# State space stage: four output buffers, a bfloat16 bias, another order of loads, matrices, turns and residuals

**Trace summary.** How to read it: one execution, slowest core, us unless ns; L and a number is a source line. 1 busy time by engine, 2 the same in 40 slices (tenths; PEclk the granted TensorE clock), 3 DMA queues, 4 the chain that set the end, 5 groups by cost and what they waited for, 6 DMA issues and landing times. The chain is left out here.

```text
span 1124.4 us, 26105 instructions
## 1 busy us (share of the span) xinstructions
PE 952.0 (85%) x8765; PEld 614.2 (55%) x8765; DVE 822.1 (73%) x2063; ACT 700.1 (62%) x1459; POOL 471.8 (42%) x539
## 2 busy tenths in 40 slices
PE   4675799999999999998787899994966768999994
PEld 2342333334343333343455687784755557999991
DVE  5888989999999999986676555555696874644444
ACT  3696277778788877776465566673702656666660
POOL 5807222223322111222557745562403176776442
PEclk9886599999999999997888999996978767999996
DMA  7235202111111100001211322547266233332216
GB/s 212 80 111 190 100 30 74 42 40 40 47 50 51 47 31 30 3 9 32 60 61 53 92 80 74 169 124 250 62 160 171 57 104 93 83 105 76 63 56 232
DMA packets 102426, 96.85 MB, mean 86 GB/s; under 512 B 15181, under 2 KB 85672, under 8 KB 102296
## 3 DMA queue, kind: packets, MB, share of 16 engines
q1 hardware_dynamic: 88048, 75.13, 23.1%
q0 software_dynamic: 8640, 17.84, 4.6%
q10 hardware_dynamic: 5608, 2.21, 0.7%
HBM read 60.05 MB, written 34.82 MB: 84 GB/s over the span
## 5 line engine op out<-in xcount | busy, mean ns | idle before, releaser
L598 DVE TENSOR_REDUCE part<-sps 128x2 f32<-128x1024 f32 (+2 forms) x307 | 327.4, 1113 | 25.4 <-PE sps L586 15.8
L1150 ACT ACTIVATE prob<-tpa 128x1024 f32<-128x1024 f32 (+1 forms) x208 | 192.8, 927 | 51.4 <-PE tpa L1096 49.4
L945 POOL TENSOR_SCALAR_AFFINE_SELECT prob<-prob 128x512 f32<-128x512 f32 x128 | 81.2, 647 | 319.3 <-ACT prob L1150 319.3
L2066 POOL DMA_INDIRECT yk<-yo,place x142 | 145.0, 1021 | 106.6 <-ACT yo L2095 86.2
L1116 PE MATMUL ops<-prob,vs 128*32 128x512 f32 (+3 forms) x1536 | 160.9, 507 | 0.3 <-POOL prob L945 0.3
L692 POOL DMA_INDIRECT xg<-pair,slot x128 | 126.0, 984 | 79.8 <-DVE slot L1677 41.7
L1150 ACT ACTIVATE prob<-tpb 128x512 f32<-128x512 f32 (+1 forms) x224 | 126.8, 566 | 40.7 <-PE tpb L1096 40.7
L579 PE MATMUL sps<-pair 48*128 48x512 bf16 (+2 forms) x734 | 132.6, 338 | 10.1 <-DVE part L598 7.8
L2185 PE MATMUL banks<-xT,y 128*128 128x128 f32 x852 | 109.0, 279 | 1.4 <-ACT xT L2075 0.6
L2123 DVE COPY place<-xt 128x1 uint32<-128x1 uint32 x142 | 21.6, 152 | 117.1 <-ACT esg L2089 77.7
L2185 PEld LDWEIGHTS banks<-xT,y 128*128 128x128 f32 x852 | 102.9, 195 | 2.4 <-issue 1.4
(11 more groups left out here) (421 smaller groups left out, 1874.8 us busy)
## 6 DMA issues: line engine op xcount, KB each, us to landing
xt<-xg SPq DMA_DIRECT2D x142, 65.0 KB
qk<-term SPq DMA_DIRECT2D x24, 256.0 KB, 2.6
pair<-qk SPq DMA_DIRECT2D x64, 96.0 KB
arena<-kpad SPq DMA_DIRECT2D x6, 1024.0 KB, 12.4
powers<-powr SPq DMA_DIRECT2D x8, 516.0 KB, 5.7
pair<-powers SPq DMA_DIRECT2D x8, 516.0 KB, 4.6
pair<-qk SPq DMA_DIRECT2D x64, 64.0 KB
pair<-yk SPq DMA_DIRECT2D x8, 512.0 KB, 6.9
```

Source lines behind the costliest of these rows:

```text
L598: return nc.vector.tensor_reduce(to, src, AX.X, ALU.max, negate=True)
L945: nc.gpsimd.affine_select(out=blk, in_=blk, pattern=[[0, HQ], [1, P]], compare_op=ALU.is_ge, fill=0.0, base=0, channel_multiplier=-1).then ...
L1150: nc.scalar.activation(prob[:, at:at + len(units), 0:n], slot_of(t, m)[:, :, 0:n], ACT.Exp, scale=float(HD) ** -0.5).then_inc(exp_done, 1)
L2066: nc.gpsimd.indirect_dma_start(out=d.yk, out_offset=bass.IndirectOffsetOnAxis(ap=place[:, u:u + 1], axis=0), in_=yo[u][:], in_offset=None) ...
```

**Timings so far.**

| what | before |
|---|---|
| time, median of 3 | 1122.77 us |
| profiled execution: its own time, its span | 1125.85 us, 1124.4 us |
| mean granted clock of TensorE | 0.909 |
| busy share: TensorE, VectorE, ScalarE, GpSimd | 85%, 73%, 62%, 42% |
| the stage in the trace | about 766 to 859 us |
| VectorE's wait for the states, 2 times | 8.6 us in all |
| ScalarE's Gelu waiting for stores, 4 times | 7.7 us in all |
| local parts waiting for matrices 4 to 7 | 8.1 us in all |

**Computes.**

```python
def _L1_attn_ref(x, in_W, in_b, log_dt, C, log_A_real, A_imag, D_skip, glu_W, glu_b, out_W, out_b):
    x_in = x @ in_W.T + in_b
    u = jnp.swapaxes(x_in, 1, 2)
    ...
    k = 2.0 * jnp.einsum('hn,hnl->hl', Ceff, K).real
    y = jnp.fft.irfft(u_f * k_f, n=n)[..., :Lseq]      # y = u convolved with k
    y = y + u * D_skip[:, None]
    y = jax.nn.gelu(y, approximate=False)
    z = jnp.einsum('oh,bhl->bol', glu_W, y) + glu_b[None, :, None]
    a, g = jnp.split(z, 2, axis=1)
    y = jnp.swapaxes(a * jax.nn.sigmoid(g), 1, 2)
    return y @ out_W.T + out_b + x

x = x + gb * _L0_ffn_ref(h, ...)          # two expert outputs of a token are summed here
h = _layernorm(x, axis=-1) * (1 + ca) + sa
x = x + ga * _L1_attn_ref(h, ...)
```

**Change tried.** The loads of the expert outputs, with their wait for the last scatters, move from the end of layer 0's block to the start of the state space block. The bias is split by VectorE into three bfloat16 pieces, which stand in rows 0 to 2 of one tile and are summed by a bfloat16 matmul with ones. Matrix 4 goes to a place that is free earlier, and is loaded behind the sixth addition. Twelve of the 16 turns come first and the other four in the next step. VectorE takes all eight residuals, three of them before the transposes of the states. Gelu writes to four buffers in turn instead of two. VectorE adds the two outputs of a token in all eight half batches, as before.

```diff
--- before.py
+++ after.py
@@ -2349,13 +2349,11 @@
             def _(sp):
                 routed.sync(sp)
                 experts.sync(sp)
-                for u in range(UN):
-                    sp.wait_ge(w.y_out[layer][u], 16 * len(range(u, NTILE, UN)))
                 if layer == 0:
                     sp.wait_ge(experts.sh_added, NB)
-                    for s in range(2 * NB):
-                        w.first.load(sp, s)
                 else:
+                    for u in range(UN):
+                        sp.wait_ge(w.y_out[layer][u], 16 * len(range(u, NTILE, UN)))
                     combined.sync(sp)
 
             @block.gpsimd
@@ -2708,17 +2706,23 @@
         matrix = lambda x, at: x[:, at:at + CI * P].rearrange("p (c l) -> p c l", l=P)
         flat, vflat = arena[:].rearrange("p a x -> p (a x)"), vr[:].rearrange("p n a g l -> p (n a g l)")
         low = [matrix(flat, u * CI * P) for u in range(4)]
-        tz = low + [matrix(vflat, (2 + u) * CI * P) for u in range(2)] + low[0:2]
+        tz = low + [matrix(w.room, 0)] + [matrix(vflat, (2 + u) * CI * P) for u in range(2)] + low[0:1]
         qc = vflat[:, 0:4 * NG * NT].rearrange("p (k g t) -> p k g t", k=4, g=NG)
         hflat = h_all[:].rearrange("p t g a b -> p (t g a b)")
         hT = [hflat[:, u * ST:(u + 1) * ST] for u in range(2)]
-        yl = [x.rearrange("p (g l) -> p g l", g=GI) for x in (q.rearrange("p k g a b -> p (k g a b)"), y_odd)]
+        late = [flat[:, CI * P + u * ST:CI * P + (u + 1) * ST] for u in range(2)]
+        yl = [x.rearrange("p (g l) -> p g l", g=GI) for x in (q.rearrange("p k g a b -> p (k g a b)"), y_odd, *late)]
+        sflat = s_all[:].rearrange("p t g a b -> p (t g a b)")
+        rest = [sflat[:, u * C:(u + 1) * C] for u in range(2)]
+        piece = [sflat[:, (2 + u) * C:(3 + u) * C].bitcast(BF16)[:, 0:C] for u in range(3)]
+        inb_rows = sb("inb_rows", [P, C], BF16)
 
         i_step, r_step = sem("i_step"), sem("r_step4")
-        EARLY, ON_POOL = 2, 4
+        EARLY = 3
         pool_normed, last_normed = sem("pool_normed"), sem("last_normed")
-        modr_set, x_added = sem("modr_set"), sem("x_added")
-        TURNED = [0, 7, 9, 12, 2 * NI]
+        modr_set = sem("modr_set")
+        TURNED = [0, 12, 2 * NI, 2 * NI, 2 * NI]
+        turn_bank = lambda k: bank[:, 4 + (k % 4 if k < NI else k % 2), :]
         tr_done, hT_done, u_ps, u_out = (sem("str_done"), sem("shT_done"), sem("u_ps"), sem("u_out"))
         s_ps, s_out, hc_done = sem("s_ps4"), sem("s_out4"), sem("hc_done")
         root_done = sem("c_root")
@@ -2726,7 +2730,8 @@
         shifted, norm_done, turn_ps, turn_out = sem("shifted4"), sem("norm4"), sem("turn_ps"), sem("turn_out")
         tz_in = [sem(f"tz_in{n}") for n in range(NI)]
         t_ps, y_ps, y_out = sem("t_ps"), sem("y_ps"), sem("y_out4")
-        y_st = [sem(f"y_st{u}") for u in range(2)]
+        y_st = [sem(f"y_st{u}") for u in range(4)]
+        b_step, inb_set = sem("b_step"), sem("inb_set")
         with nc.Block(no_gpsimd_drain=True) as block:
             @block.sync
             def _(sp):
@@ -2734,20 +2739,25 @@
                     src = bass.AP(d.kpad.tensor, n * (CI * 2 * P) + 1, [[1, P], [2 * P, CI], [1, P]])
                     sp.dma_start(tz[n], src).then_inc(tz_in[n], 16)
 
+                for u in range(UN):
+                    sp.wait_ge(w.y_out[0][u], 16 * len(range(u, NTILE, UN)))
+                for s in range(2 * NB):
+                    w.first.load(sp, s)
                 for n in range(4):
                     matrix_in(n)
+                sp.wait_ge(x_done, 6)
+                matrix_in(4)
                 sp.wait_ge(s_ps, NI)
-                for n in (4, 5):
+                for n in (5, 6):
                     matrix_in(n)
-                for n in (6, 7):
-                    sp.wait_ge(t_ps, n - 5)
-                    matrix_in(n)
+                sp.wait_ge(t_ps, 1)
+                matrix_in(7)
                 for n in range(NI):
                     sp.wait_ge(y_out, n + 1)
                     dst = bass.AP(d.yt.tensor, n * (CI * TOK), [[P, P], [CG * TOK, GI], [1, P]])
-                    sp.dma_start(dst, yl[n % 2]).then_inc(y_st[n % 2], 16)
-                for u in range(2):
-                    sp.wait_ge(y_st[u], 16 * (NI // 2))
+                    sp.dma_start(dst, yl[n % 4]).then_inc(y_st[n % 4], 16)
+                for u in range(4):
+                    sp.wait_ge(y_st[u], 16 * (NI // 4))
 
             @block.vector
             def _(dve):
@@ -2780,6 +2790,16 @@
                     dst = s_all[:, :, n * GI:(n + 1) * GI].rearrange("p t g a b -> p (g a b) t")
                     v.transpose(dst, src).then_inc(s_out, 1)
 
+
+                b_link = Chain(dve, b_step)
+                b_link(v.tensor_copy(piece[0], inb[:]))
+                b_link(v.tensor_tensor(rest[0], inb[:], piece[0], ALU.subtract))
+                b_link(v.tensor_copy(piece[1], rest[0]))
+                v.tensor_tensor(rest[1], rest[0], piece[1], ALU.subtract)
+                b_link(v.tensor_scalar(piece[2], piece[1], m.ident[:, 1:2], None, ALU.mult))
+                b_link(v.scalar_tensor_tensor(out=piece[2], in0=piece[0], scalar=m.ident[:, 0:1], in1=piece[2], op0=ALU.mult, op1=ALU.add))
+                v.scalar_tensor_tensor(out=inb_rows[:], in0=rest[1], scalar=m.ident[:, 2:3], in1=piece[2], op0=ALU.mult,
+                                       op1=ALU.add).then_inc(inb_set, 1)
 
                 combine(dve, 0)
                 combine(dve, 1)
@@ -2799,6 +2819,9 @@
                 link(v.tensor_tensor(w.moda[:, 0], w.moda[:, 0], m.outb[:].rearrange("p (o c) -> p o c", o=1).to_broadcast([P, NB, C]), ALU.add))
                 v.tensor_tensor(w.moda[:, 0], w.moda[:, 0], w.gate[:, 2], ALU.mult)
                 v.tensor_tensor(w.moda[:, 1], w.moda[:, 1], w.gate[:, 2], ALU.mult).then_inc(modr_set, 1)
+                for s in range(EARLY):
+                    residual(s)
+                    into_x(s)
                 for n in range(NI):
                     states_out(n)
                 dve.wait_ge(s_out, NI)
@@ -2817,6 +2840,7 @@
 
 
                 PIECE = NG // 4
+                dve.wait_ge(t_ps, 5)
                 for k in range(4):
                     gs = slice(k * PIECE, (k + 1) * PIECE)
                     hr, hi = (h_all[:, :, gs, a, :].rearrange("p t g b -> p g b t") for a in range(2))
@@ -2829,7 +2853,7 @@
                     v.tensor_tensor(h_c[:, gs, 0, :], qc[:, 0, gs], qc[:, 1, gs], ALU.subtract)
                     v.scalar_tensor_tensor(out=h_c[:, gs, 1, :], in0=qc[:, 2, gs], scalar=-1.0, in1=qc[:, 3, gs], op0=ALU.mult,
                                            op1=ALU.subtract).then_inc(hc_done, 1)
-                for s in range(ON_POOL, 2 * NB):
+                for s in range(EARLY, 2 * NB):
                     residual(s)
                     ins = into_x(s)
                 link(ins)
@@ -2843,18 +2867,6 @@
                         ins = nc.gpsimd.tensor_scalar(h[:, t, :], w.x[:, t, :], w.rstd[:, t:t + 1], shift[:, t:t + 1], ALU.mult, ALU.add)
                     ins.then_inc(pool_normed, 1)
 
-                link = Chain(pool, x_added)
-                pool.wait_ge(modr_set, 1)
-                for s in range(ON_POOL):
-                    b = s // 2
-                    if s == EARLY:
-                        pool.wait_ge(hc_done, 4)
-                    pool.wait_ge(tr_done, s + 1)
-                    hs, xs = h[:, 4 * s:4 * s + 4, :], w.x[:, 4 * s:4 * s + 4, :]
-                    link(nc.gpsimd.tensor_tensor(hs, hs, w.moda[:, 1, b:b + 1, :].to_broadcast([P, 4, C]), ALU.mult))
-                    link(nc.gpsimd.tensor_tensor(hs, hs, w.moda[:, 0, b:b + 1, :].to_broadcast([P, 4, C]), ALU.add))
-                    link(nc.gpsimd.tensor_tensor(xs, xs, hs, ALU.add))
-
             @block.scalar
             def _(act):
                 def root(b):
@@ -2887,12 +2899,12 @@
                     for k in range(first, last):
                         n, a = divmod(k, 2)
                         act.wait_ge(turn_ps, k + 1)
-                        nc.scalar.copy(vr[:, n, a].rearrange("p g l -> p (g l)"), bank[:, 4 + k % 4, :]).then_inc(turn_out, 1)
+                        nc.scalar.copy(vr[:, n, a].rearrange("p g l -> p (g l)"), turn_bank(k)).then_inc(turn_out, 1)
 
                 def gelu(n):
                     act.wait_ge(y_ps, n + 1)
-                    after(act, y_st[n % 2], 16 * (n // 2))
-                    nc.scalar.activation(yl[n % 2], bank[:, (4 + n) % 8, :].rearrange("p (g l) -> p g l", g=GI), ACT.Gelu).then_inc(y_out, 1)
+                    after(act, y_st[n % 4], 16 * (n // 4))
+                    nc.scalar.activation(yl[n % 4], bank[:, (4 + n) % 8, :].rearrange("p (g l) -> p g l", g=GI), ACT.Gelu).then_inc(y_out, 1)
 
                 for b in range(NB):
                     if b + 1 < NB:
@@ -2928,8 +2940,10 @@
                 def project(s):
                     after(pe, u_out, s - 1)
```

(10 more changed lines are left out.)

**Predicted.** VectorE was taken to bound the stage's first half, until 805.5 us, then a chain through scan, state parts and stores. Scan 1.5 to 2, matrix 0.4, tail 1.6, less 0.7, were put together at 3 to 4 us: 1119.2 us, range 1115.5 to 1122.8.

**Effect.** About level: a run takes 0.48% less time than it did.

| | before | after |
|---|---|---|
| median, 20 runs each on the same chip | 1125.31 us | 1119.2 us |
| ratio after / before, 95% interval | | 0.9952 (0.9935 to 0.9968) |
| profiled execution: span | 1124.4 us | 1118.0 us |
| busy: TensorE, VectorE, ScalarE, GpSimd | 952.0, 822.1, 700.1, 471.8 us | 948.1, 825.9, 699.6, 452.8 us |

The changed kernel is faster by 0.48% (0.32 to 0.65), about 5.4 us (3.6 to 7.3) of 1125.3; the two medians differ by 6.1 us.

A forecast was written before the change was run, and what follows sets the result against it.

The forecast's parts named there:

- the scan: Scan on VectorE, behind the states' transposes: begins near 816.5 us instead of 818.3, 1.5 to 2 us gained.
- the tail: End of the stage: with four buffers the last Gelu starts right behind the last state part, 1.6 us gained.
- the wait for the last matrix: Ahead of the state parts, which were taken to follow the scan: the last matrix comes sooner, 0.4 us gained.
- The sum for the stage: State space stage of layer 1: all gains and losses together make it 3 to 4 us shorter.
- the way to the other side: Four turns ahead of the second root hold VectorE over 1 us, residuals delay transposes, scatters give nothing: 1124.5 us; slower 0.07.
- The states 3.5 us sooner: States on TensorE: with a one-pass bfloat16 bias and earlier turns they could begin some 3.5 us before 811.7.
- Five residuals on VectorE alone end before the last store lands: After the scan, without GpSimd beside it: 5 x 2.1 us from about 840.5, ending near 851.6, not the limit.
- More of the state parts at the low clock, 0.7 us: State parts on TensorE: perhaps 0.7 us more of them runs at the low clock, set against the gain.
- The layers behind the stage would keep what it gains: Work behind the stage: it moves with the stage's gain of 3 to 4 us.

**Why the prediction was right, and which of its terms were not.**

The forecast was 1119.2 us, faster by 3.6 us than the 1122.8 known then. The time is 1119.2 us, and beside the kernel before the gain is 5.4 us (3.6 to 7.3). The direction was right, and so were two of the places, the scan and the tail; the main one, the wait for the last matrix, was put at 0.4 us. That the time agrees to the tenth is luck: the kernel before, timed beside it, took 1125.3 us, and the higher start and the larger gain cancel. The sum for the stage, 3 to 4 us, was too small: in the first pair of traces the stage is 5.6 us shorter, with the second profile 6.2. Its own terms (1.5 to 2, 0.4 and 1.6 gained, 0.7 lost) add up to 2.8 to 3.3.

The main cause of the measured gain is that TensorE no longer waits for late 1 MB matrices ahead of the state parts, which start 4.3 us sooner after the stage's first load. In the kernel before, VectorE had its first piece ready at 833.97 us, but the state parts began at 837.15, behind the last matrix: 3.2 us. In the changed kernel the last local part ends 0.7 us ahead of that piece. With matrix 4 alone loaded late again the state parts began 2.6 to 2.7 us later than in the changed kernel, and still 1.65 us sooner than before, since the states end sooner and the queue of the last matrices with them. So the early matrix 4 is worth about 2.7 of the 4.3 us, and the earlier queue the rest. In the whole time this step doesn't show by itself: with matrix 4 late the ratio stayed at 0.9949, and its interval is 2.4 us to either side. That a late start of the state parts does reach the whole time is shown by a larger step: with matrices 3 and 4 both late they began 6.4 us later, and the kernel took 1126.04 us against 1119.26.

That the time freed could be kept needed the other parts: with the early matrix alone in the kernel before, the state parts began 2.97 us sooner and the block ended 1.06 us sooner, because VectorE's residuals ended last; that kernel's ratio, 0.9979 (0.9954 to 1.0004), is not clear of 1. No run took back the bias, the moved loads or the order of the turns.

Point by point:

- "The state parts follow the scan, plus 0.4 us since the last matrix comes sooner." This is the step that failed. In the kernel before they didn't follow the scan, they followed the last matrix, and the term is worth 3.1 us. The forecast had not compared the end of VectorE's first piece (833.97) with the start of the state parts (837.15).
- The scan 1.5 to 2 us sooner, limited by three residuals on VectorE: right in mechanism, 1.2 to 1.3 us in size. The rest went into the way to the other side that the forecast named: between its first and second root ScalarE copied out four turns instead of two, and VectorE waited 2.13 us for the second root instead of 0.64. At the fourth root it waited 0.87 us instead of 0.31. So its last `moda` operation ended 1.3 us later although its first addition began 0.7 us sooner. The waits are from the traces; no run put the turns back. The wait for the second root, before and after:

```profile
788.02 0.20 DVE L2760 RECIPROCAL rstd<-t 128x8 f32<-128x8 f32 x1 [0.64 <-ACT t L2863]
```

```profile
788.84 0.20 DVE L2770 RECIPROCAL rstd<-t 128x8 f32<-128x8 f32 x1 [2.13 <-ACT t L2875]
```

- The states 3.5 us sooner: they began 1.9 and 2.2 us sooner. The scan didn't hang on it, as their transposes waited for VectorE's residuals.
- What the three early residuals cost: with four residuals on GpSimd again the scan began 1.0 us sooner. What they bring: VectorE then ended 2.8 us later, and the next block's first load came at 89.0 us after the stage's first, instead of 86.2 to 86.9.
- Five residuals on VectorE alone end before the last store lands: right. VectorE ended at 852.24 us (forecast 851.6); the last store, issued at 850.49, landed no sooner than 852.8, as no store at the end of this stage took under 2.3 us; and the next block's first load was issued at 853.49.
- The last Gelu 1.6 us sooner with four buffers: right in mechanism. From the last state part's end, 853.51, to the Gelu at 855.41 it was 1.9 us, which the forecast took as 1.6. The stretch from the last state part to the next block shrank by 1.87 us, and grew by 1.6 us again with two buffers in place of four.
- More of the state parts at the low clock, 0.7 us: they took 0.60 us longer in the first profile of the changed kernel, and 0.14 us less than before in the second. So the size of this term isn't settled; the last section has what the clock did.
- The layers behind the stage would keep what it gains: right. From the next block's first load to the end it took 265.4 us before and 264.5 after.

**What to carry to other kernels.**

Ahead of a join, compare the ends of all that meet there, here a piece from VectorE and a local part that hangs on a transfer; the gap between the earlier end and the start of the work is the term, and a row that shows no wait on its own line can hide it one line higher. A transfer that queues behind a late event is moved by finding it a place that is free before that event: each 1 MB matrix taken out of the queue was worth 2.6 to 3.8 us at the join. Where several chains end a block within 2 us of each other, undoing one part tells little about the whole gain, and the parts' worths don't add up.

**What the runs showed of the hardware.**

TensorE's clock in the state parts varied from profile to profile, and with it their time, 15.14 to 16.96 us for the same 512 matmuls. Windows of 2 us of the kernel after (us, busy time and count of TensorE's matmuls, granted clock, share and rate of transfers):

```profile
826.00:828.00 2.00, 1.26 (x32) 0.84 1.14 272
828.00:830.00 2.00, 0.00 (x0) 0.50 0.11 27
830.00:832.00 2.00, 1.84 (x32) 0.50 0.01 4
832.00:834.00 2.00, 1.21 (x28) 0.50 0.00 0
834.00:836.00 2.00, 2.00 (x44) 0.50 0.04 8
836.00:838.00 2.00, 2.00 (x52) 0.60 0.00 0
838.00:840.00 2.00, 2.00 (x81) 1.00 0.46 131
```

The clock fell to 0.50, 1.2 GHz, while TensorE had gaps between local parts, and was back at 1.00, 2.4 GHz, only in the window from 838, some 5 us after the state parts began at 832.88. In the kernel with matrix 4 early alone they began at 836.30, and the window from 838 to 840 already had 0.94: there they took 15.17 us. Windows of 0.5 us put the part of the state parts that ran at 0.50 at 4.7 us in this profile (16.96 us in all), 3.4 in the second profile of the same kernel (16.22) and 1.2 with matrices 3 and 4 late (15.14). As an estimate from these three, the 512 matmuls take about 14.5 us at the full clock, and each microsecond at the low clock adds half of one. By the Trainium skill, TensorE: Matmul & The Clock Gate, Part 1, the clock depends on how busy the array has been recently, and its two states are these two rates; the windows agree. So a gain or a loss of 1 us ahead of such a stretch can be hidden or doubled by the clock in a single profile, as in the changed kernel with matrix 4 loaded late, where the state parts took 0.8 to 1.6 us less than in the changed kernel itself. Whether later starts shorten them in general stays open: the kernel before started them late too, and they took 16.36 us.
